# Expert token picks as one 512-column matmul per token tile, in four column groups, and four transposes back

## The diff under test

The operands of the pick change places. `vals` is padded with zeros from 5 to 32 columns and becomes the stationary operand (128 x 32); the whole one-hot tile streams past it in one matmul of 512 columns. Token tile n writes partitions 32j to 32j+31 of the bank `cp`, j = n % 4, so each of four column groups adds up 8 of the 32 tiles. ScalarE then copies the whole bank to `fourths` (128 x 512), TensorE turns it back with four transposes of 128 x 128 fp32 into the bank `tp` in step 10 (for expert 0, right after its picks), and VectorE adds the four parts of each number into `picked` and makes the indices, in step 11 and no longer 9. TensorE's instructions of the experts are written out for all eight, where the middle six were a loop.

```diff
--- before.py
+++ after.py
@@ -1057,7 +1057,8 @@
         prob = sb("prob", [P, NT, E])
         probr = sb("probr", [P, TT, E, B])
         rest = sb("rest", [P, NT, E])
-        vals = sb("vals", [P, NT, E, PARTS], BF16)
+        vals = sb("vals", [P, NT, E, 32], BF16)
+        fourths = sb("fourths", [P, KE])
         probt = sb("probt", [P, T])
         same = sb("same", [P, P], BF16)
         before = sb("before", [P, P], BF16)
@@ -1142,6 +1143,8 @@
         hot_done = sem("hot_done")
         hot_used = sem("hot_used")
         picked_up = sem("picked_up")
+        fourths_out = sem("fourths_out")
+        picks_t = sem("picks_t")
         idx_done = sem("idx_done")
         moved = sem("idx_moved")
         gathered = sem("gathered")
@@ -1183,6 +1186,10 @@
 
         def experts(eng, body):
 
+            if eng is nc.tensor:
+                for e in range(E):
+                    body(e)
+                return
             body(0)
             with eng.Fori(1, E - 1) as e:
                 body(e)
@@ -1258,7 +1265,7 @@
             for t in range(TT):
                 last = nc.tensor.transpose(tp[:, t * P:(t + 1) * P], slot[:, t * P:(t + 1) * P], idn[:])
             last.then_inc(slot_t, 1)
-            pe.wait_ge(vals_done, 5)
+            pe.wait_ge(vals_done, 6)
 
             def pick(e, tiles):
 
@@ -1266,10 +1273,16 @@
                     if n == 0:
                         wait(pe, x_split, e * C)
                     pe.wait_ge(hot_done, e * NT + n + 1)
-                    for s in range(KT):
-                        last = nc.tensor.matmul(cp[:, s * PARTS:(s + 1) * PARTS], hot[n % 4][:, s * P:(s + 1) * P],
-                                                vals[:, n, e, :], start=n == 0 and s == 0, stop=n == NT - 1, skip_group_check=True)
-                    last.then_inc(hot_used, 1)
+                    j = n % 4
+                    nc.tensor.matmul(cp[32 * j:32 * (j + 1), :], vals[:, n, e, :], hot[j][:], start=n < 4,
+                                     stop=n >= NT - 4, skip_group_check=True).then_inc(hot_used, 1)
+
+            def turn_picks(e):
+
+                pe.wait_ge(fourths_out, e + 1)
+                for s in range(KT):
+                    last = nc.tensor.transpose(tp[:, s * P:(s + 1) * P], fourths[:, s * P:(s + 1) * P], idn[:])
+                last.then_inc(picks_t, 1)
 
             def down_product(e, f):
                 pe.wait_ge(h_split, e * FC + f + 1)
@@ -1297,6 +1310,7 @@
                     last.then_inc(x_t, 1)
 
             pick(0, range(NT))
+            turn_picks(0)
             transpose_x(0, range(C))
 
             def body(e):
@@ -1315,6 +1329,8 @@
                     last.then_inc(up, 1)
                     if 1 <= f <= 8 and not is_last(e):
                         pick(e + 1, range(4 * f - 4, 4 * f))
+                    if f == 10 and not is_last(e):
+                        turn_picks(e + 1)
                     if f >= 1:
                         down_product(e, f - 1)
                 if not is_last(e):
@@ -1408,6 +1424,9 @@
                                             ALU.is_equal).then_inc(hot_done, 1)
 
             def indices(e):
+                dve.wait_ge(picks_t, e + 1)
+                nc.vector.tensor_reduce(picked[:, :, :], tp[:, :].rearrange("p (s j v) -> p s v j", s=KT, j=4)[:, :, 0:PARTS, :],
+                                        AX.X, ALU.add).then_inc(picked_up, 1)
                 dve.wait_ge(picked_up, e + 1)
                 nc.vector.scalar_tensor_tensor(nidx[:, :], picked[:, :, 0], float(P), picked[:, :, 1], ALU.mult, ALU.add).then_inc(idx_done, 1)
                 nc.vector.tensor_tensor(nrv[:, :], picked[:, :, 3], picked[:, :, 4], ALU.add).then_inc(idx_done, 1)
@@ -1454,7 +1473,7 @@
                         dve.wait_ge(idx_done, 3 * (e + 1))
                         nc.vector.tensor_copy(idx[:, :], nidx[:, :]).then_inc(moved, 1)
                         nc.vector.tensor_copy(rv[:, :], nrv[:, :]).then_inc(moved, 1)
-                    if f == 9 and not last_e:
+                    if f == 11 and not last_e:
                         dve.wait_ge(moved, 2 * (e + 1))
                         indices(e + 1)
                     if last_e and f >= GW - 1:
@@ -1519,8 +1538,8 @@
 
             def pick_up(e):
                 act.wait_ge(hot_used, (e + 1) * NT)
-                wait(act, idx_done, 3 * e)
-                nc.scalar.copy(picked[:, :, :], cp[:, 0:KT * PARTS].rearrange("p (s v) -> p s v", s=KT)).then_inc(picked_up, 1)
+                wait(act, picks_t, e)
+                nc.scalar.copy(fourths[:, :], cp[:, :]).then_inc(fourths_out, 1)
 
             def high_w1(e, g):
 
@@ -1596,6 +1615,7 @@
             nc.gpsimd.iota(iota32[:, :], pattern=[[1, KE]], base=1, channel_multiplier=0)
             nc.gpsimd.iota(tile_id[:, :], pattern=[[1, NT]], base=0, channel_multiplier=0)
             nc.gpsimd.iota(row_id[:, :], pattern=[[0, 1]], base=0, channel_multiplier=1).then_inc(zeroed, 1)
+            nc.gpsimd.memset(vals[:, :, :, PARTS:32], 0.0).then_inc(vals_done, 1)
             pool.wait_ge(zeroed, 5)
             nc.gpsimd.tensor_copy(iota[:, :], iota32[:, :]).then_inc(consts, 1)
             nc.gpsimd.tensor_copy(vals[:, :, :, 0], tile_id[:, :].unsqueeze(2).broadcast_to([P, NT, E])).then_inc(vals_done, 1)
@@ -1603,11 +1623,11 @@
 
             pool.wait_ge(prob_done, 1)
             nc.gpsimd.tensor_copy(vals[:, :, :, 2], prob[:, :, :]).then_inc(vals_done, 1)
-            pool.wait_ge(vals_done, 3)
+            pool.wait_ge(vals_done, 4)
             nc.gpsimd.tensor_tensor(rest[:, :, :], prob[:, :, :], vals[:, :, :, 2], ALU.subtract).then_inc(rested, 1)
             pool.wait_ge(rested, 1)
             nc.gpsimd.tensor_copy(vals[:, :, :, 3], rest[:, :, :]).then_inc(vals_done, 1)
-            pool.wait_ge(vals_done, 4)
+            pool.wait_ge(vals_done, 5)
             nc.gpsimd.tensor_tensor(rest[:, :, :], rest[:, :, :], vals[:, :, :, 3], ALU.subtract).then_inc(rested, 1)
             pool.wait_ge(rested, 2)
             nc.gpsimd.tensor_copy(vals[:, :, :, 4], rest[:, :, :]).then_inc(vals_done, 1)
```

## The computation

```python
x = _layernorm(x + self_attention(x))      # 16 x 256 tokens of 512 features
x = _layernorm(x + cross_attention(ctx_1024, x))
# expert block: N = 4096 tokens, E = 8 experts, F = 2048
k = int(CAPACITY_FACTOR * N / E)           # 512
route_prob = jax.nn.softmax(xf @ Ws + bs, axis=-1).T
route_vals, routes = jax.lax.top_k(route_prob, k)
xin = xf[routes]                           # each expert takes its 512 best tokens
h = jax.nn.gelu(jnp.einsum('ekd,edf->ekf', xin, W1) + b1[:, None, :])
out = jnp.einsum('ekf,efd->ekd', h, W2) + b2[:, None, :]
out = out * route_vals[..., None]
final = jnp.zeros((N, D), dtype=x.dtype).at[routes.reshape(-1)].add(out.reshape(-1, D))
x = _layernorm(x + final)
```

## Where the time went without the edit

| | before |
|---|---|
| measured time, median of 3 | 2112.86 us |
| the profiled execution: its own time | 2108.79 us |
| the profiled execution: span | 2107.1 us |
| TensorE matmuls (PE) busy | 1907.7 us, 91% |
| TensorE weight loads (PEld) busy | 1442.6 us, 68% |
| VectorE (DVE) busy | 1310.2 us, 62% |
| ScalarE (ACT) busy | 1098.9 us, 52% |
| GpSimd (POOL) busy | 397.1 us, 19% |
| mean granted TensorE clock, as a share of full speed | 0.966 |
| `L1270` PE MATMUL cp<-vals,hot, 1024 of them, starts | 1309.7 to 1950.6 us |

### One profiled run, no edit

One profiled execution on the slowest core, in us unless ns is written; L12 is line 12 of the kernel. 1 busy time (PEld: TensorE's weight loads), 2 busy tenths in 40 slices (PEclk: granted clock), 3 DMA queues, 4 the chain that ended last, 5 costly groups with the idle time before them and its releaser, 6 DMA issues. The chain is left out here.

```text
span 2107.1 us, 41930 instructions
## 1 busy us (share of the span) xinstructions
PE 1907.7 (91%) x12543; PEld 1442.6 (68%) x12543; DVE 1310.2 (62%) x4030; ACT 1098.9 (52%) x3113; POOL 397.1 (19%) x486
## 2 busy tenths in 40 slices
PE   4889999999999999999999741799999999999995
PEld 3676777677667767766776521687888878787884
DVE  2567777777777777777767668445344443535366
ACT  2576666666656766666676430344434343444441
POOL 1112122122212221221221130001102111111143
PEclk8999999999999999999999875899999999999998
DMA  7456665756665666657566430124143332324184
GB/s 206 111 143 151 166 166 140 172 140 164 153 159 150 152 155 158 164 150 163 140 158 166 103 127 20 61 99 146 66 139 124 120 125 100 105 100 144 64 280 180
DMA packets 103997, 291.22 MB, mean 138 GB/s; under 512 B 22336, under 2 KB 28608, under 8 KB 95296
## 3 DMA queue, kind: packets, MB, share of 16 engines
q1 hardware_dynamic: 96640, 272.06, 47.7%
q0 software_dynamic: 7232, 17.83, 3.2%
HBM read 122.03 MB, written 33.55 MB: 74 GB/s over the span
## 5 line engine op out<-in xcount | busy, mean ns | idle before, releaser
L838 ACT ACTIVATE pr<-head,nmax 128x256 f32<-128x256 f32 (+1 forms) x1024 | 452.5, 456 | 180.7 <-DVE nmax L657 178.6
L420 PE MATMUL head<-ident,pr 128*128 128x128 f32 x1792 | 288.0, 278 | 42.7 <-ACT pr L838 42.2
L1557 ACT ACTIVATE h<-h,b1t 128x512 f32<-128x512 f32 x128 | 88.1, 688 | 401.1 <-PE h L1313 399.3
L1444 DVE TENSOR_TENSOR h_lo<-h,h_hi 128x512 fp32r<-128x512 f32 x128 | 88.7, 693 | 329.0 <-ACT h_hi L1561 329.0
L666 DVE COPY pt<-head 128x512 f32<-128x512 f32 (+1 forms) x288 | 184.6, 641 | 119.4 <-PE outT L436 118.1
L420 PEld LDWEIGHTS head<-ident,pr 128*128 128x128 f32 x1792 | 203.6, 140 | 67.3 <-ACT pr L838 64.4
L657 DVE CUSTOM_DVE_ANT_0 head<-head,maskb 128x256 f32<-128x256 f32 x512 | 206.5, 445 | 27.4 <-PE head L407 26.3
L838 ACT ACTIVATION_READ_ACCUMULATOR pr<-head,nmax 128x1 f32 x1024 | 215.8, 211 | 0.0
L1283 PE MATMUL y<-w_hi,h_hi 128*128 128x512 f32 x512 | 205.6, 402 | 0.5
L657 DVE CUSTOM_DVE_ANT_0 head<-head,causal 128x128 f32<-128x128 f32 (+1 forms) x512 | 172.2, 378 | 51.3 <-PE head L407 35.8
L1313 PE MATMUL h<-fxt_hi,w_hi 128*128 128x512 f32 x512 | 199.9, 390 | 1.4 <-DVE fxt_lo L1433 1.4
(11 more groups left out here) (224 smaller groups left out, 3988.1 us busy)
## 6 DMA issues: line engine op xcount, KB each, us to landing
w1raw<-in_w SPq DMA_DIRECT2D x32, 1024.0 KB, 5.7
w2raw<-in_w SPq DMA_DIRECT2D x32, 1024.0 KB, 4.8
qs_self<-qp_hi SPq DMA_DIRECT2D x128, 128.0 KB, 2.4
qs_self<-qp_lo SPq DMA_DIRECT2D x128, 128.0 KB, 2.4
ks_self<-kp_hi SPq DMA_DIRECT2D x128, 128.0 KB, 2.4
ks_self<-kp_lo SPq DMA_DIRECT2D x128, 128.0 KB, 2.4
ks_cross<-kp_hi SPq DMA_DIRECT2D x128, 128.0 KB, 2.4
ks_cross<-kp_lo SPq DMA_DIRECT2D x128, 128.0 KB, 2.4
```

Source lines behind the costliest of these rows:

```text
L420: last = nc.tensor.transpose(hb[h % HG][:, col:col + P], pr[h % 2][:, t * T + k * P:t * T + (k + 1) * P], ident[:])
L838: last = nc.scalar.activation(pr[h % 2][:, t * T:t * T + w], hb[h % HG][:, t * T:t * T + w], ACT.Exp, scale=-1.0, bias=nmax[:, h, t:t + 1] ...
L1444: nc.vector.tensor_tensor(hp[f % 2][1][:], h[:, :], hp[f % 2][0][:].bitcast(F32), ALU.subtract).then_inc(h_split, 1)
L1557: nc.scalar.activation(h[:, :], hps[f % 2][:, :], ACT.Gelu_apprx_tanh, bias=b1t[:, e, f:f + 1]).then_inc(gelu, 1)
```

## Expected

TensorE was taken to bound the kernel in the expert phase. Picks 6 us, transposes 4 and start 2 sum to 12 us, less a little for offsets that may hide: 2122 us, range 2106 to 2146.

## Measured

Change in run time: +0.47%.

The kernel took 2121.92 us after the change (median of 6 runs, 2119.51 to 2126.10) against 2112.61 us before (6 runs beside them, 2108.91 to 2114.28): a ratio of 1.0047, 95% interval 1.0033 to 1.0061, so 7 to 13 us slower. The profiled execution took 2124.23 us, with a span of 2122.5 us.

The account below looks back on a forecast made before the run.

Parts of the forecast that it names:

- Column groups stream side by side: In each group of picks, the four 512-column matmuls need little over one distance, 0.23 us; without overlap, 24 us added.
- Something is lost going in and out of the narrow shape: Around each group of picks on TensorE, 0.16 us of overlap is lost going in and coming out: about 0.6 a group.
- The term for the picks: TensorE's 56 groups of picks in the expert phase each cost 0.1 us more than before, adding 6 us.
- the small matmuls' 0.50: Before the change, a group of 16 small matmuls between h and y matmuls costs TensorE 0.50 us, 28 us for 56.
- Transposes 4 us: The transposes back are new work on TensorE, four taking 0.60 us, 7 times: adds 4 us.
- start 2 us: Behind expert 0's picks, which stand alone, the whole-bank copy, half-clock transposes and reduction add 2 us.
- the later indices hold nothing up: Later experts' indices come two steps later and still ahead of need.
- Writing out TensorE's loop gives nothing: Writing out the experts' loop should give nothing, as expert 0 is written out already and keeps the same distances.
- offsets that may hide: A little taken off the 12 us sum, for small offsets in the new form that may not show.

## Afterwards

### Why the prediction was right: the time and the mechanism, not every term

**The main cause.** The new pick matmuls (which find each expert's tokens) overlap as hoped, and yet TensorE saves nothing: what the overlap gives is lost at the two changes of array shape around every visit. A visit (the picks of four tiles of 128 tokens, between an up product, of h matmuls, and a down product, of y matmuls) cost 0.50 to 0.53 us with 16 small matmuls and costs 0.53 us with four overlapped ones. Two comparisons show it. With the four matmuls in one narrow group, so that nothing overlaps, a visit took 1.16 us; with the products' own full width, where nothing overlaps either, 0.88: the narrow shape costs 0.28 us a visit. And with eight tiles a visit and half as many visits, a visit took 0.74 us, 0.21 more and not 0.53: the 0.28 is paid per visit and not per matmul. With nothing saved, everything that the new form needs besides is a loss, and the kernel went from 2112.61 to 2121.92 us. The parts, from the two traces: routing (the ranking of the tokens, ahead of the experts) 3.4 us, transposes back 3.4, the way from the picks to expert 0's products 1.7, picks 3.1 more than the small ones in the same written-out program, less 2.8 that go with writing it out (the last two together are the 0.3 us between the visits of the two kernels). That is 8.8 us for 9.3 measured (7 to 13 by the interval). The eight-tile kernel as a whole ran in 2108.32 us, ratio 0.9972 to the kernel before, but 7.6 of the 16.9 us that its visits save against the change come from each expert's first visit no longer waiting for its one-hot tiles (the picks' operand, written by VectorE), which the small matmuls could have had too; that was not tried.

**Column groups stream side by side: right.** Four matmuls in four groups take 0.40 us, one takes 0.39. With all four in one group and all else equal a visit took 1.16 us in place of 0.53, and the kernel 2153.73 us. The Trainium skill, "TensorE: Matmul & The Clock Gate", Part 3 (Packing small matmuls), states a speedup of 2.38 for three such groups of 512 columns; these traces agree that they run concurrently, as four last 0.40 us in four groups and 1.04 us in one.

**Something is lost going in and out of the narrow shape: right, and near in size.** The forecast took two lost overlaps of 0.16 us and put a visit at about 0.6; it costs 0.53, 0.3 over the one ordinary distance of 0.23. The distances are longer by 0.08 into the picks, 0.10 out of them and 0.11 from the first y matmul to the second. Not each of the three is a loss of its own: the kernel before, which never changed the shape, has 0.31 us between these y matmuls too. What is shown is the sum. A 128-column operand, which keeps the products' shape, removed it: no overlap, but 0.88 to 0.90 us a visit, 0.28 less than four in one narrow group, and 2139.69 us. The Trainium skill, "TensorEngine Tiling (Array Packing)", Key Properties, says that a change of tiling mode drains the engine. The traces agree that it costs; whether it is a full drain they don't tell, as the y matmul starts 0.33 us after picks of 0.39.

**The term for the picks was 6 us and the traces show 3.1**, about half as much: 0.6 was forecast for a visit and 0.53 came in most; the small matmuls' 0.50 was read rightly, with 0.50 to 0.51 in the written-out program. Against the kernel as it was, with its loop, the visits cost only 0.3 us more.

**Transposes 4 us, start 2 us: right**, with 3.4 and 1.7 measured (the start is the way from the first pick to expert 0's products). The transposes cost 0.44 us a time and not 0.60, with a little more behind each. That the later indices hold nothing up was right too: the phase of the products grew by 6.2 us, and the transposes, the visits and a later rise of the clock (2.6 us, in that profile alone) fill these.

**Writing out TensorE's loop gives nothing: wrong.** The forecast compared expert 0 with the others by their product distances alone. With the small matmuls kept in the written-out program the visits cost 35.7 us against 38.5, most of it where each expert's first visit follows its one-hot tiles closely (1.50 against 1.82 us); 192 register instructions of 46 ns are gone from there. It wasn't tried alone; with the loop kept and only the operand padded, the first visits of the third and the later experts still cost 1.82 to 1.85 us.

**The padded operand costs nothing: the step that was missing.** The forecast counted work on TensorE and behind the picks and left out a memset of 6912 elements per partition on GpSimd, in the diff for all to see. It took 5.85 us, and VectorE's copy beside it 5.43 in place of 2.82. The padded layout alone, put into the kernel before, lengthened the routing from 63.7 to 67.1 us and the kernel by a ratio of 1.0027 (1.0017 to 1.0036). With the zeros written by ScalarE the stretch was still 65.9 us: 1.2 us was the memset's, and 2.1 go with GpSimd's writes into wider rows, by exclusion. The Trainium skill, "SBUF — State Buffer", Terms, says that VectorE and GpSimd arbitrate for one pair of ports, held for the whole instruction; that the copy ends 0.14 us after the memset fits it.

So 2122 against 2121.92 us owes much to luck. The forecast's terms, 6 + 4 + 2, make 12 us, which is 2125; it took 3 of them off for "offsets that may hide", and no row stands behind these 3. Then 3.4 us that it left out stand against 2.8 that it didn't credit and picks that it sized 3 us too high.

### What to carry to other kernels

Packing small matmuls into column groups pays in TensorE time only when enough of them stand together: here the change of shape cost 0.28 us a visit, over half of the 0.50 us of the 16 small matmuls that it was to save, and each further set of four cost 0.21 us. Put the shape changes in as few places as buffers allow, and compare with the issue pace of what is replaced (26 ns a small matmul here), not with its columns. Compare at the same grouping, too. An estimate from these numbers: eight tiles in small matmuls would cost about 0.50 + 0.42 = 0.92 us a visit against 0.74, 5 us less for packing over 28 visits, while the routing, the transposes and the way to expert 0 cost 8.5 us more; so packing would still lose. That kernel wasn't run.

And price the new layout where it is built: padding that only TensorE needs held up VectorE some 65 us ahead of its first use.

### What the runs showed of the hardware that was not expected

- GpSimd's copies of 256 numbers per partition into rows 64 bytes apart took 1.3 to 1.5 us; into rows 10 bytes apart 0.89 to 0.96.
- Going from products of 128 columns to picks of 32 columns and back cost TensorE 0.28 us, with 0.31 to 0.32 us from the last h matmul to the first narrow pick and 0.23 to a pick of full width. The weight load of the first pick started together with its matmul in both, so the load's late start doesn't tell the two apart.
- After the wait for the gathered rows, TensorE's clock comes back at a moment that varies against the start of the products. In the profile after the change the first 13 product matmuls ran at a granted clock of 0.50, the lower of the two levels (1.2 GHz), 0.43 us apart:

```profile
1341.80:1347.40 5.60, 5.60 (x13) 4.44 (x14) 0.00 (x0) 0.59 (x2) 0.00 (x0) 0.50 0.00 0
1348.00:1356.00 8.00, 8.00 (x37) 6.03 (x36) 5.79 (x11) 3.75 (x5) 0.00 (x0) 1.00 0.00 0
```

(Columns: window, its length, busy us and instructions of TensorE, its weight loads, VectorE, ScalarE, GpSimd, then the granted clock.) Each half-clock matmul costs 0.2 us, 2.6 us here. Four of the eight profiles show it, 1.7 to 2.8 us each, and four not, among them two with the whole change but for the pick's grouping or width; so it isn't counted as a cost of the change, and whether the change makes it more frequent stays open.
